# Transformer block on eight cores: a quarter of the attention turns done by 32x32 squares and DMA copies instead of TensorE

## The chip, the cores and the metric
One Trainium2 chip runs one program on its 8 NeuronCores at once. Each core takes 8 of the 64 sequences; the cores exchange nothing. The time is the device time of the slowest core, in microseconds (us). A profile shows one execution on its slowest core. PE is TensorE, PEld its weight loads, DVE VectorE, ACT ScalarE, POOL GpSimd, SP SyncE, and a q behind a name its queue.

## The reference
Two layers with different weights, each of self-attention, cross-attention and a gated feed-forward, on `x` (64 x 128 x 128) and a context (64 x 77 x 96), 16 heads of 64, float32:

```
x = attn(layernorm(x), layernorm(x), Wq1, Wk1, Wv1, Wo1, bo1) + x      # 128 keys
x = attn(layernorm(x), context,      Wq2, Wk2, Wv2, Wo2, bo2) + x      # 77 keys
h, gate = split(layernorm(x) @ Wff1 + bff1)
x = (h * gelu(gate)) @ Wff2 + bff2 + x
# attn: softmax(q @ k.T / 8) @ v for each head, then @ Wo + bo
```

## The kernel before
A core holds its 8 sequences ("batches") and all tiles in SBUF. Per head the products of the query and key weights are made once (items "p"); with the normed rows they give W (items "w"), and W with the rows of one batch the scores. V (items "v") is made per batch in two halves of 8 heads. Matmuls that need accuracy go as three matmuls of high and low parts (`three`, lines 503 to 507). Rows of x are normed and turned as items "x", the feed-forward's first product is items "a".

The work runs in software steps. In each attention a batch is cut into 4 units of 4 heads (`UPB`, `HG`), one new unit a step; unit k has its scores made in step k (L505 to L507 into `sc_ps`), its maximum taken on VectorE (L902), its exponentials on ScalarE a step later (L774, `probs`), its sums' reciprocals on VectorE (L926) and its normalization on GpSimd (L492). Three steps after the scores (`T_LAG`) TensorE turns the unit, four 128x128 transposes into the one bank `tr_ps` (`turn_probs`, L640), and ScalarE copies it to `pt` (`copy_turned`, L785), a ring of five units. Four steps after the scores of a batch's last unit (`PV_LAG`) TensorE weighs the values: 16 heads, each matmul issued as two, 32 in all, into the two banks `ot_ps` (`weigh_values`, L657). VectorE copies both banks to `ot` (L934). A step later (`Y_LAG`) TensorE projects `ot` with `wo_sb` (`project`, L670, 8 matmuls, issued as 16) into `y_ps`, which is the first of the `ot_ps` banks; VectorE adds the result to x (L863, the residual) and takes its row statistics.

So, within a batch, the step of a weighing holds scores, the turn of the next batch's first unit and the weighing; the next step scores, a turn and the projection; the two after it scores, a turn and V items. W items of the group of batches ahead lie between. What stands in which step is written in tables: `CROSS_W_AT` and the counts in `Plan`. All engines walk the same steps, each in its own program order, and wait for each other by semaphores: `turned` and `pt_s` between turn and copy, `pv` after each half of the weighing, `ot_s` after each copy of it, `y_half` after each half of the projection, `exps` for the exponentials. SyncE issues all DMAs in order: the loads at the start, then each later weight load behind a wait for the tile to be free.

Of the kernel before, what the change touches and what calls it, by code (L numbers as in the profile page):

```python
# [12 lines left out]
P = 128  # L13
# [38 lines left out]
class Attention:  # L52


    def __init__(self, n, group, keys, kv_dim, heads_per_item):
        self.n, self.G, self.J, self.E, self.HI = n, group, keys, kv_dim, heads_per_item
        self.JP = keys + keys % 2
        self.GJ = group * self.JP
        self.groups = B // group
        self.w_items = HEADS // heads_per_item  # L60


# [7 lines left out]
class Plan:  # L70
# [13 lines left out]
    def __init__(self):  # L84
# [10 lines left out]
        for L in range(LAYERS):  # L95
# [120 lines left out]
def block_kernel(nc, x_in, ctx_in, wqk, wv, wo, bo, par, w1, w2, out):  # L216
# [20 lines left out]
    with ctx:  # L237
# [37 lines left out]
        rrec = sb("rrec", [P, PRING, HG])  # L275
        pt = sb("pt", [P, TRING, HG * P])
        ot = sb("ot", [P, 2, CHUNKS // 2, P])
# [41 lines left out]
        scores, nmax_s, exps, recips, probs_normed = sem("scores"), sem("nmax_s"), sem("exps"), sem("recips"), sem("probs_normed")  # L319
        turned, pt_s = sem("turned"), sem("pt_s")  # L320

        pv, ot_s, y_half = sem("pv"), sem("ot_s"), sem("y_half")

# [13 lines left out]
        def hi_lo_count(it):  # L337

            return HI_NO[it] + 1
        HI_NO = {it: i for i, it in enumerate(it for it in no if it[0] in "pw")}  # L340

        def ff_y_ps(b):
# [15 lines left out]
        def resid_before(L, n, b):  # L358

            return residual_no(L, n, b) - B + 1  # L360

        @block.sync
        def _(sp):
# [28 lines left out]
            load_wo(0, 1)  # L392
            for L in range(LAYERS):

                sp.wait_ge(item_made, done("p", L, 0, 1, 1))
                load_raw(L, 1, 0)
                load_raw(L, 1, 1)

                splits_done(("wv", L, 0, 1))
                if L:  # L400
                    sp.wait_ge(ff_y, L * B)
                load_wv(L, 1)
                if L:

                    sp.wait_ge(y_half, 2 * att_batch(L, 0, 0))
                    load_wo(L, 1)

                sp.wait_ge(item_made, done("p", L, 1, 1, 1))
                sp.dma_start(raw_f, w1[L]).then_inc(f1_in, 16)
                if L + 1 < LAYERS:  # L410
                    splits_done(("wv", L, 1, 1))
                    load_wv(L + 1, 0)

                    sp.wait_ge(y_half, 2 * att_batch(L, 1, 0))
                    load_wo(L + 1, 0)

                    splits_done(("f1", L, 0, 1))
                    load_raw(L + 1, 0, 0)
                    load_raw(L + 1, 0, 1)
            STORES = (FG, B - 2, B)  # L420
# [81 lines left out]
        def _(pe):  # L502
# [128 lines left out]
            def turn_probs(L, n, b, q, k):  # L631
                J = PHASES[n].J
                pe.wait_ge(probs_normed, k + 1)
                if L and n == 0 and b == 0 and q == 0:
                    pe.wait_ge(resid, residual_no(L - 1, 2, B - 1) + 1)
                if k:

                    pe.wait_ge(pt_s, k)
                for t in range(HG):
                    ins = nc.tensor.transpose(tr_ps[0:J, t * P:(t + 1) * P], probs[:, k % PRING, t, 0:J], ident[:])  # L640
                ins.then_inc(turned, 1)

            def weigh_values(L, n, b, q, k):

                J, ab, R = PHASES[n].J, att_batch(L, n, b), residual_no(L, n, b)
                pe.wait_ge(pt_s, k + 1)
                pe.wait_ge(ot_s, 2 * ab)
                if R:

                    pe.wait_ge(resid, R)  # L650
                if (n, b) == (0, 0):
                    pe.wait_ge(item_out, done("p", L, 0, 1, 1))
                pe.wait_ge(item_out, done("v", L, n, b, 1))
                for half in range(2):
                    for h in range(half * HEADS // 2, (half + 1) * HEADS // 2):
                        u, t, col = k - UPB + 1 + h // HG, h % HG, h % (HEADS // 2) // 2 * P
                        ins = nc.tensor.matmul(ot_ps[half][DH * (h % 2):DH * (h % 2) + DH, col:col + P],  # L657
                                               v_sb[0:J, ab % VRING, h * DH:(h + 1) * DH],
                                               pt[0:J, u % TRING, t * P:(t + 1) * P], start=True, stop=True)
                    ins.then_inc(pv, 1)  # L660

            def project(L, n, b, q, k):
# [3 lines left out]
                for half in range(2):  # L666
                    pe.wait_ge(ot_s, 2 * ab + half + 1)
                    for ch in range(CHUNKS // 2):
                        c = half * CHUNKS // 2 + ch
                        ins = nc.tensor.matmul(y_ps[:, 0:P], ot[:, half, ch, :], wo_sb[:, n, c, :], start=(c == 0), stop=(c == CHUNKS - 1))  # L670
                    ins.then_inc(y_half, 1)

            def ff_project(L, b, chunks=range(FC)):
                if b == 0 and L == 0:
                    pe.wait_ge(f2_in, 16)
                if chunks[0] == 0 and (b >= FG or b % 2 == 0):

                    if b < FG:
                        pe.wait_ge(*((pt_s, (L + 1) * LAYER_UNITS) if b == 0 else (ot_s, (L + 1) * LAYER_UNITS // 2)))
                    else:  # L680
# [15 lines left out]
            for S in STEPS:  # L696
# [6 lines left out]
                unit = unit_at(S - T_LAG)  # L703
                if unit:
                    turn_probs(*unit)
# [27 lines left out]
        def _(act):  # L733
# [34 lines left out]
            def exponentials(L, n, b, q, k):  # L768
                ph = PHASES[n]
                act.wait_ge(nmax_s, k + 1)  # L770
                if k >= PRING:
                    act.wait_ge(turned, k - PRING + 1)
                for t in range(HG):
# [5 lines left out]
            def copy_turned(L, n, b, q, k):  # L779
                J = PHASES[n].J  # L780
                act.wait_ge(turned, k + 1)
                if k >= TRING:

                    act.wait_ge(pv, (k - TRING) // 2 + 1)
                nc.scalar.copy(pt[0:J, k % TRING, :], tr_ps[0:J, :]).then_inc(pt_s, 1)  # L785

            for S in STEPS:
# [9 lines left out]
                unit = unit_at(S - T_LAG)  # L797
                if unit:
                    copy_turned(*unit)
                for it in plan.late.get(S - 1, []) + plan.rest.get(S, []):  # L800
                    item_hi(it)

        @block.vector
        def _(dve):
# [65 lines left out]
            def row_moments(X):  # L870
# [24 lines left out]
            for S in STEPS:  # L895
# [27 lines left out]
                if unit:  # L923
                    k = unit[4]
                    dve.wait_ge(exps, k + 1)
                    nc.vector.reciprocal(rrec[:, k % PRING, :], rsum[:, k % PRING, :]).then_inc(recips, 1)  # L926
                unit = unit_at(S - PV_LAG)
                if unit and unit[3] == UPB - 1:
                    ab = att_batch(*unit[:3])
                    for half in range(2):  # L930
                        dve.wait_ge(pv, 2 * ab + half + 1)
                        if ab:
                            dve.wait_ge(y_half, 2 * (ab - 1) + half + 1)
                        nc.vector.tensor_copy(ot[:, half, :, :], ot_ps[half][:].rearrange("p (c n) -> p c n", n=P)).then_inc(ot_s, 1)  # L934
                unit = unit_at(S - Y_LAG)
                last_rows = unit and unit[3] == UPB - 1

# [78 lines left out]
```

## Time and profile before

| | us |
|---|---|
| median of 3 runs (lowest to highest) | 452.29 (452.08 to 452.39) |
| the profiled execution | 452.26 |
| its span, slowest core (all cores) | 450.5 (449.2 to 450.5) |
| TensorE busy, of the span | 438.4 (97%) |
| ScalarE | 332.3 (74%) |
| VectorE | 320.3 (71%) |
| GpSimd | 171.4 (38%) |

The granted TensorE clock was 1.000 on all cores. The busy time says how long an engine had at least one instruction in flight; TensorE's matmuls overlap, so their single durations add up to more. The chain of waits is followed back from the last instruction: its pieces are what the end of the program hung on. Start times in the timeline are microseconds from the span's start.

### The profile page before, as it was taken

How to read it: one execution, taken by the hardware profiler on the slowest of the kernel's cores; microseconds unless marked ns; L12 is line 12 of the kernel's file. 1: busy time of each engine (PE TensorE's matmuls, PEld its weight loads, DVE VectorE, ACT ScalarE, POOL GpSimd, SP SyncE). 2: the span in 40 equal slices, each digit the busy share in tenths (PEclk: the TensorE clock that was granted, in tenths of full speed). 3: DMA queues.
4: the chain of work that ended last, by engine and by line, in shares of the span. 5: the costliest groups of instructions: out<-in, count | busy, mean ns of one | idle time of the engine just before them, and what ended most of it. 6: DMA issues, size and time to landing. Idle time of an engine off the chain costs nothing.

```text
span 450.5 us, 10660 instructions; the slowest of 8 cores (449.2 to 450.5 us)
## 1 busy us (share of the span) xinstructions
PE 438.4 (97%) x3702; PEld 392.4 (87%) x3702; DVE 320.3 (71%) x780; ACT 332.3 (74%) x1343; POOL 171.4 (38%) x220
## 2 busy tenths in 40 slices
PE   8999999999999999999999999999999999999997
PEld 8878898888998997888988889898899899888897
DVE  3979687687767666765779776768876776676564
ACT  2787888778888877875368978787888788676722
POOL 2445643432324553431222545333423334434320
PEclk9999999999999999999999999999999999999999
DMA  7910000003001002000022000000100000000001
GB/s 202 265 37 0 2 2 1 0 3 95 1 10 39 2 2 95 1 1 2 1 83 82 1 2 1 1 1 2 49 1 2 1 2 2 0 2 1 1 1 48
DMA packets 4661, 11.81 MB, mean 26 GB/s; under 512 B 1344, under 2 KB 1856, under 8 KB 4608
## 3 DMA queue, kind: packets, MB, share of 16 engines
q1 hardware_dynamic: 4608, 11.13, 8.2%
q8 instruction: 30, 0.49, 0.4%
q14 instruction: 23, 0.19, 0.1%
HBM read 10.61 MB, written 0.52 MB: 25 GB/s over the span
## 4 chain that ended last, share of the span: by engine, by line
PE 86%; DVE 5%; ACT 5%; issue 2%; POOL 1%; ACTq 0%; POOLq 0%; DVEq 0%
PE ot_ps L657 13%; PE ot_ps L670 12%; PE tr_ps L640 11%; PE it_ps L505 9%; PE it_ps L507 8%; PE it_ps L506 8%; PE sc_ps L505 7%; PE sc_ps L506 5%; PE sc_ps L507 5%; ACT probs L774 3%; PE tr_ps L685 2%; PE ot_ps L685 2%; PE it_ps L525 1%; PE it_ps L563 1%; DVE xn L891 1%
## 5 line engine op out<-in xcount | busy, mean ns | idle before, releaser
L492 POOL TENSOR_TENSOR probs<-probs,rrec 128x308 f32<-128x308 f32 (+1 forms) x128 | 111.7, 873 | 213.2 <-DVE rrec L926 213.0
L774 ACT ACTIVATE probs<-sc_ps,nmax 128x128 f32<-128x128 f32 (+1 forms) x512 | 171.4, 357 | 6.4 <-DVE nmax L902 6.1
L774 ACT ACTIVATION_READ_ACCUMULATOR probs<-sc_ps,nmax 128x1 f32 x512 | 110.3, 215 | 0.0
L785 ACT COPY pt<-tr_ps 77x512 f32<-77x512 f32 (+1 forms) x128 | 75.7, 591 | 40.8 <-PE tr_ps L640 40.4
L821 DVE TENSOR_TENSOR w_lo<-it_ps,w_hi 128x312 fp32r<-128x312 f32 (+1 forms) x128 | 73.5, 584 | 28.8 <-ACT w_hi L748 27.4
L748 ACT CAST w_hi<-it_ps 128x312 fp32r<-128x312 f32 (+1 forms) x128 | 64.2, 506 | 30.8 <-PE it_ps L507 27.8
L902 DVE TENSOR_REDUCE nmax<-sc_ps 128x4 f32<-128x308 f32 (+1 forms) x128 | 73.5, 575 | 7.3 <-PE sc_ps L507 6.0
L640 PE MATMUL tr_ps<-ident,probs 128*128 128x128 f32 (+1 forms) x512 | 77.3, 273 | 0.2
L640 PEld LDWEIGHTS tr_ps<-ident,probs 128*128 128x128 f32 (+1 forms) x512 | 62.8, 143 | 8.5 <-issue 1.0
L657 PE MATMUL ot_ps<-pt,v_sb 128*64 128x128 f32 (+1 forms) x1024 | 63.0, 276 | 0.0
L670 PE MATMUL ot_ps<-wo_sb,ot 128*128 128x128 f32 x512 | 62.4, 275 | 0.0
L657 PEld LDWEIGHTS ot_ps<-pt,v_sb 128*64 128x64 f32 (+1 forms) x1024 | 55.2, 137 | 5.7 <-issue 5.7
L670 PEld LDWEIGHTS ot_ps<-wo_sb,ot 128*128 128x128 f32 x512 | 59.7, 192 | 0.0
L505 PE MATMUL sc_ps<-w_hi,xt_hi 128*128 128x312 f32 (+1 forms) x128 | 52.2, 408 | 4.6 <-ACT probs L774 3.8
L934 DVE COPY ot<-ot_ps 128x512 f32<-128x512 f32 x64 | 42.9, 685 | 11.1 <-PE ot_ps L657 10.6
L830 DVE COPY v_sb<-it_ps 128x512 f32<-128x512 f32 (+1 forms) x64 | 43.4, 681 | 3.0 <-PE it_ps L507 1.6
L506 PE MATMUL sc_ps<-w_lo,xt_hi 128*128 128x312 f32 (+1 forms) x128 | 45.0, 352 | 0.0
L507 PE MATMUL sc_ps<-w_hi,xt_lo 128*128 128x312 f32 (+1 forms) x128 | 44.9, 351 | 0.0
L505 PE MATMUL it_ps<-xt_hi,a_hi 128*128 128x256 f32 x128 | 38.5, 301 | 2.0 <-DVE xt_lo L854 0.9
L507 PE MATMUL it_ps<-xt_hi,a_lo 128*128 128x256 f32 x128 | 36.1, 282 | 0.0
L506 PE MATMUL it_ps<-xt_lo,a_hi 128*128 128x256 f32 x128 | 36.0, 281 | 0.0
L505 PEld LDWEIGHTS sc_ps<-w_hi,xt_hi 128*128 128x128 f32 x128 | 24.1, 189 | 13.4 <-ACT probs L774 6.1
(96 smaller groups left out, 699.3 us busy)
## 6 DMA issues: line engine op xcount, KB each, us to landing
raw<-in_wqk SPq DMA_DIRECT2D x4, 512.0 KB, 5.4
wo_sb<-in_wo SPq DMA_DIRECT2D x4, 512.0 KB, 7.4
raw<-in_wqk SPq DMA_DIRECT2D x4, 448.0 KB, 7.8
hid<-in_wv SPq DMA_DIRECT2D x2, 512.0 KB, 6.7
raw<-in_w SPq DMA_DIRECT2D x2, 512.0 KB, 4.0
hid<-in_wv SPq DMA_DIRECT2D x2, 384.0 KB, 6.8
f_sb<-in_w SPq DMA_DIRECT2D x1, 512.0 KB, 12.3
bo_bc<-in_bo SPq DMA_DIRECT2D x1, 384.0 KB, 10.2
```

Source lines behind the costliest of these rows:

```text
L492: nc.gpsimd.tensor_tensor(pr, pr, rrec[:, k % PRING, :].unsqueeze(2).to_broadcast([P, HG, J]), ALU.mult).then_inc(probs_normed, 1)
L505: nc.tensor.matmul(out_, l_hi, r_hi, start=True, stop=False)
L506: nc.tensor.matmul(out_, l_hi, r_lo, start=False, stop=False)
L507: return nc.tensor.matmul(out_, l_lo, r_hi, start=False, stop=True)
L640: ins = nc.tensor.transpose(tr_ps[0:J, t * P:(t + 1) * P], probs[:, k % PRING, t, 0:J], ident[:])
L657: ins = nc.tensor.matmul(ot_ps[half][DH * (h % 2):DH * (h % 2) + DH, col:col + P], v_sb[0:J, ab % VRING, h * DH:(h + 1) * DH], pt[0:J, u % ...
L670: ins = nc.tensor.matmul(y_ps[:, 0:P], ot[:, half, ch, :], wo_sb[:, n, c, :], start=(c == 0), stop=(c == CHUNKS - 1))
L748: nc.scalar.copy(w_hi[:, w_slot(g), cols], src[:, 0:ph.HI * ph.GJ]).then_inc(item_hi_s, 1)
L774: ins = nc.scalar.activation(probs[:, k % PRING, t, 0:ph.J], sc_ps[k % 2][:, t * ph.JP:t * ph.JP + ph.J], ACT.Exp, bias=nmax[:, k % PRING, ...
L785: nc.scalar.copy(pt[0:J, k % TRING, :], tr_ps[0:J, :]).then_inc(pt_s, 1)
L821: nc.vector.tensor_tensor(w_lo[:, w_slot(g), cols], src[:, 0:ph.HI * ph.GJ], w_hi[:, w_slot(g), cols].bitcast(F32), ALU.subtract).then_inc ...
L902: nc.vector.tensor_reduce(nmax[:, k % PRING, :], sc_ps[k % 2][:, 0:HG * ph.JP].rearrange("p (h j) -> p h j", h=HG)[:, :, 0:ph.J], AX.X, AL ...
```

## The change
- `turn_squares`: of each batch the first unit (4 heads) is no longer turned by TensorE. VectorE transposes its 32x32 squares in place of that, one instruction for all squares, from `probs` to `sq`, in the step where TensorE turned it. A square then holds the right numbers, but squares lie in the wrong place. SyncE moves them (`move_squares`) from `sq` to `pt_sq`, 32 rows of 512 bytes each: 16 DMAs of 16 KB a batch in self-attention, 12 in cross-attention (8 of them, and 4 of 16 rows). It does that when VectorE has made the squares and TensorE has finished the weighing of the batch before, which reads the same `pt_sq`. The weighing waits for all moves, and VectorE's next squares too. `pt` now holds three units.
- The weighed values' first half is copied to `ot` by ScalarE (`copy_weighed`), the second still by VectorE, with a semaphore for each half.
- In cross-attention the projection of all batches but the last is cut in two (`in_two_steps`): the first half in its step, the second a step later. Residual and statistics follow it.
- In cross-attention both V halves of a batch stand in one step, the one ahead of a weighing; in self-attention one W item moves two steps on, and in cross-attention the second group's W items lie one or two to a step.
- SyncE's later weight loads are put into the same steps, between the moves.

```diff
+BY_SQUARES = 1
+BY_PE = UPB - BY_SQUARES
-VRING, PRING, TRING = 2, 4, 5
+VRING, PRING = 2, 4
+SQUARE, SQUARES = 32, 4
...
-              2 * [2] + 2 * [5] + 2 * [6] + 3 * [9] + 3 * [10] + 2 * [13] + 2 * [14])
+              [2, 3, 4, 4, 5, 5, 6, 7, 8, 8, 9, 9, 10, 11, 12, 13])
...
-                for s, count in enumerate((0, 0, 3, 1, 0, 2, 2, 0)):
+                for s, count in enumerate((0, 0, 3, 1, 0, 1, 2, 1)):
...
-                        late = half if n or b % 2 else 0
+                        late = 1 if n else half if b % 2 else 0
...
+def in_two_steps(n, b):
+    return n == 1 and b < B - 1
...
+        def copy_weighed(engine, copy, ab, half):
+            engine.wait_ge(pv, 2 * ab + HALF_NO[half] + 1)
+            if ab:
+                engine.wait_ge(y_half, 2 * (ab - 1) + half + 1)
+            copy(ot[:, half, :, :], ot_ps[half][:].rearrange("p (c n) -> p c n", n=P)).then_inc(ot_s[half], 1)
...
+            def move_squares(L, n, b):
+                ab = att_batch(L, n, b)
+                sp.wait_ge(squares_turned, (ab + 1) * BY_SQUARES)
+                if ab:
+                    sp.wait_ge(pv, 2 * ab)
+                for j in range(PHASES[n].squares):
+                    rows = min(SQUARE, (PHASES[n].J - j * SQUARE + 15) // 16 * 16)
+                    for i in range(SQUARES):
+                        sp.dma_start(pt_sq[j * SQUARE:j * SQUARE + rows, i], sq[i * SQUARE:i * SQUARE + rows, j]).then_inc(moved, 16)
...
                 for half in range(2):
+                    if half == 0:
+                        pe.wait_ge(moved, moved_by(ab))
                     for h in range(half * HEADS // 2, (half + 1) * HEADS // 2):
-                        u, t, col = k - UPB + 1 + h // HG, h % HG, h % (HEADS // 2) // 2 * P
+                        u, t, col = h // HG, h % HG, h % (HEADS // 2) // 2 * P
+                        turned_h = pt_sq[0:J, :, h, :] if u < BY_SQUARES else pt[0:J, u - BY_SQUARES, t * P:(t + 1) * P]
...
                 if unit and unit[3] == UPB - 1 and not closing:
-                    project(*unit)
+                    project(*unit, range(1 if in_two_steps(*unit[1:3]) else 2))
+                halved = unit_at(S - Y_LAG - 1)
+                if halved and halved[3] == UPB - 1 and in_two_steps(*halved[1:3]):
+                    project(*halved, (1,))
...
+            def turn_squares(L, n, b, q, k):
+                ab, squares = att_batch(L, n, b), PHASES[n].squares
+                dve.wait_ge(probs_normed, k + 1)
+                if q == 0 and ab:
+                    dve.wait_ge(moved, moved_by(ab - 1))
+                nc.vector.transpose(sq[:, 0:squares, HG * q:HG * (q + 1), :].rearrange("p j t c -> p t j c"),
+                                    probs[:, k % PRING, :, 0:squares * SQUARE].rearrange("p t (j c) -> p t j c", c=SQUARE)
+                                    ).then_inc(squares_turned, 1)
```

How this stands in the program. First TensorE, one late batch of cross-attention, from a weighing (`ot_ps<-pt,v_sb`) over the projection (`ot_ps<-wo_sb,ot`) and V (`it_ps<-wv_hi,c_hi`) to the next scores, before; L505 to L507 with `sc_ps` are scores, L640 turns:

```order
L640 MATMUL tr_ps<-ident,probs 77x128 x4
L657 MATMUL ot_ps<-pt,v_sb 64x128 x16
L505 MATMUL sc_ps<-w_hi,xt_hi 128x312
L506 MATMUL sc_ps<-w_lo,xt_hi 128x312
L507 MATMUL sc_ps<-w_hi,xt_lo 128x312
L640 MATMUL tr_ps<-ident,probs 77x128 x4
L670 MATMUL ot_ps<-wo_sb,ot 128x128 x8
L505 MATMUL sc_ps<-w_hi,xt_hi 128x312
L506 MATMUL sc_ps<-w_lo,xt_hi 128x312
L507 MATMUL sc_ps<-w_hi,xt_lo 128x312
L505 MATMUL it_ps<-wv_hi,c_hi 77x512
L506 MATMUL it_ps<-wv_lo,c_hi 77x512
```

and the same place after (L711 weighs, L690 turns, L723 projects):

```order
L711 MATMUL ot_ps<-pt_sq,v_sb 64x128 x4
L711 MATMUL ot_ps<-pt,v_sb 64x128 x12
L555 MATMUL sc_ps<-w_hi,xt_hi 128x312
L556 MATMUL sc_ps<-w_lo,xt_hi 128x312
L557 MATMUL sc_ps<-w_hi,xt_lo 128x312
L690 MATMUL tr_ps<-ident,probs 77x128 x4
L723 MATMUL ot_ps<-wo_sb,ot 128x128 x4
L555 MATMUL sc_ps<-w_hi,xt_hi 128x312
L556 MATMUL sc_ps<-w_lo,xt_hi 128x312
L557 MATMUL sc_ps<-w_hi,xt_lo 128x312
L690 MATMUL tr_ps<-ident,probs 77x128 x4
L723 MATMUL ot_ps<-wo_sb,ot 128x128 x4
```

The turn ahead of the weighing is gone, four of the weighing's matmuls read `pt_sq`, the second half of the projection stands behind the next turn, and V has moved on.

SyncE, the middle of the first layer, before: the loads of the feed-forward, V and projection weights and of the next layer's query and key weights.

```order
L409 DMA raw<-in_w 128x1024
L369 DMA hid<-in_wv 128x1024
L375 DMA wo_sb<-in_wo 128x1024
L366 DMA raw<-in_wqk 128x1024 x2
L366 DMA raw<-in_wqk 128x896 x2
```

and after:

```order
L456 DMA raw<-in_w 128x1024
L404 DMA hid<-in_wv 128x1024
L437 DMA pt_sq<-sq 32x128 x24
L437 DMA pt_sq<-sq 16x128 x4
L437 DMA pt_sq<-sq 32x128 x8
L437 DMA pt_sq<-sq 16x128 x4
L437 DMA pt_sq<-sq 32x128 x8
L437 DMA pt_sq<-sq 16x128 x4
L410 DMA wo_sb<-in_wo 128x1024
L437 DMA pt_sq<-sq 32x128 x8
L437 DMA pt_sq<-sq 16x128 x4
L401 DMA raw<-in_wqk 128x1024 x2
```

Each load now stands behind the moves of earlier batches and ahead of those of later ones.

## Rows read from the trace of the kernel before

**Rows 1.** The page: busy us (share of the span) and instructions:

```profile
PE 438.4 (97%) x3702; PEld 392.4 (87%) x3702; DVE 320.3 (71%) x780; ACT 332.3 (74%) x1343; POOL 171.4 (38%) x220
```

**Rows 2.** The page: the chain that ended last, shares by engine:

```profile
PE 86%; DVE 5%; ACT 5%; issue 2%; POOL 1%; ACTq 0%; POOLq 0%; DVEq 0%
```

**Rows 3.** Chain in order of time, self-attention: start, us, what:

```profile
62.80 0.44 PE tr_ps L640 x4
63.23 1.90 PE ot_ps L657 x32
```

**Rows 4.** The same chain, one late cross-attention batch, layer 1:

```profile
392.76 0.34 PE sc_ps L505
...
393.83 1.79 PE ot_ps L670 x16
395.62 0.15 PE sc_ps L505
...
396.06 0.23 PE it_ps L505
...
396.75 0.45 PE tr_ps L640 x4
...
397.93 0.89 ACT probs L774 x6
...
399.09 0.41 PE sc_ps L505
```

**Rows 5.** Waits, 348 to 433 us: us, times, longest:

```profile
PEld sc_ps L505 <- ACT probs L774: 1.7, 3, 0.6
PEld ot_ps L657 <- issue: 1.6, 9, 0.4
```

**Rows 6.** Timeline of PE, weighings of layer 0: start us, us, what:

```profile
37.25 1.97 PE L657 MATMUL ot_ps<-pt,v_sb 128*64 128x128 f32 x32
...
117.96 1.97 PE L657 MATMUL ot_ps<-pt,v_sb 128*64 128x128 f32 x32
...
128.91 1.97 PE L657 MATMUL ot_ps<-pt,v_sb 128*64 128x128 f32 x32
...
140.42 1.97 PE L657 MATMUL ot_ps<-pt,v_sb 77*64 77x128 f32 x32
...
162.29 1.97 PE L657 MATMUL ot_ps<-pt,v_sb 77*64 77x128 f32 x32
...
200.39 1.97 PE L657 MATMUL ot_ps<-pt,v_sb 77*64 77x128 f32 x32
...
211.37 1.97 PE L657 MATMUL ot_ps<-pt,v_sb 77*64 77x128 f32 x32
```

**Rows 7.** Timeline of SP, program's start: issues:

```profile
1.63 0.43 SPq L382 DMA_DIRECT2D par_sb<-in_par  x1
...
3.52 0.74 SPq L372 DMA_DIRECT2D x<-in_x  x1
...
5.73 0.66 SPq L390 DMA_DIRECT2D hid<-in_ctx  x1
```

**Rows 8.** DMA issues: count, KB each, us from issue to landing:

```profile
out_y<-x SPq DMA_DIRECT2D x2, 128.0 KB, 1.9
```

**Rows 9.** Groups by line and form: busy us, mean ns, idle before:

```profile
L934 DVE COPY ot<-ot_ps 128x512 f32<-128x512 f32 x64 | 42.9, 685 | 11.1 <-PE ot_ps L657 10.6
...
L785 ACT COPY pt<-tr_ps 128x512 f32<-128x512 f32 x64 | 38.2, 596 | 13.2 <-PE tr_ps L640 12.9
...
L506 PE MATMUL sc_ps<-w_lo,xt_hi 128*128 128x512 f32 x64 | 25.3, 395 | 0.0
...
L506 PE MATMUL it_ps<-wv_lo,xt_hi 128*128 128x512 f32 x32 | 12.6, 393 | 0.0
...
L459 POOL TENSOR_TENSOR x<-x,bo_bc 128x512 f32<-128x512 f32 x6 | 7.7, 1278 | 0.0
...
L854 DVE TENSOR_TENSOR xt_lo<-xn,xt_hi 128x512 fp32r<-128x512 f32 x6 | 4.2, 692 | 4.5 <-ACT xt_hi L753 4.5
```

More of the change, by code:

```diff
@@ L60, in __init__ @@
         self.w_items = HEADS // heads_per_item
+        self.squares = -(-keys // SQUARE)
 SELF = Attention(0, 2, P, P, 2)
@@ L319, in block_kernel @@
         scores, nmax_s, exps, recips, probs_normed = sem("scores"), sem("nmax_s"), sem("exps"), sem("recips"), sem("probs_normed")
-        turned, pt_s = sem("turned"), sem("pt_s")
-        pv, ot_s, y_half = sem("pv"), sem("ot_s"), sem("y_half")
+        turned, pt_s, squares_turned, moved = sem("turned"), sem("pt_s"), sem("squares_turned"), sem("moved")
+        pv, y_half = sem("pv"), sem("y_half")
+        ot_s = [sem(f"ot_s{i}") for i in range(2)]
         gate, gelu, ff_y = sem("gate"), sem("gelu"), sem("ff_y")
@@ L340, in block_kernel, with turned_by_pe, wait_probs_free, moved_by @@
         HI_NO = {it: i for i, it in enumerate(it for it in no if it[0] in "pw")}
+        def turned_by_pe(k):
+            return k // UPB * BY_PE + max(0, k % UPB + 1 - BY_SQUARES)
+        def wait_probs_free(engine, k):
+            if k % UPB < BY_SQUARES:
+                engine.wait_ge(squares_turned, k // UPB * BY_SQUARES + k % UPB + 1)
+            else:
+                engine.wait_ge(turned, turned_by_pe(k))
+        def moved_by(ab):
+            return 16 * SQUARES * sum(PHASES[bb // B % 2].squares for bb in range(ab + 1))
         def ff_y_ps(b):
@@ new lines, in _ @@
+            for S in STEPS:
+                L, T = divmod(S, PERIOD)
+                if L < LAYERS and S >= 0:
+                    if T == 0:
+                        sp.wait_ge(item_made, done("p", L, 0, 1, 1))
+                        load_raw(L, 1, 0)
+                        load_raw(L, 1, 1)
+                    if T == 2:
+                        splits_done(("wv", L, 0, 1))
+                        if L:
+                            sp.wait_ge(ff_y, L * B)
+                        load_wv(L, 1)
+                    if T == 3 and L:
+                        sp.wait_ge(y_half, 2 * att_batch(L, 0, 0))
+                        load_wo(L, 1)
+                    if T == 28:
+                        sp.wait_ge(item_made, done("p", L, 1, 1, 1))
+                        sp.dma_start(raw_f, w1[L]).then_inc(f1_in, 16)
+                    if T == 28 and L + 1 < LAYERS:
+                        splits_done(("wv", L, 1, 1))
+                        load_wv(L + 1, 0)
+                    if T == UNITS + 12 and L + 1 < LAYERS:
+                        sp.wait_ge(y_half, 2 * att_batch(L, 1, 0))
+                        load_wo(L + 1, 0)
+                    if T == UNITS + 19 and L + 1 < LAYERS:
+                        splits_done(("f1", L, 0, 1))
+                        load_raw(L + 1, 0, 0)
+                        load_raw(L + 1, 0, 1)
+                unit = unit_at(S - T_LAG)
+                if unit and unit[3] == BY_SQUARES - 1:
+                    move_squares(*unit[:3])
@@ L645, in weigh_values @@
                 J, ab, R = PHASES[n].J, att_batch(L, n, b), residual_no(L, n, b)
-                pe.wait_ge(pt_s, k + 1)
-                pe.wait_ge(ot_s, 2 * ab)
+                pe.wait_ge(pt_s, turned_by_pe(k))
+                for half in range(2):
+                    pe.wait_ge(ot_s[half], ab)
                 if R:
@@ L665, in project @@
                     pe.wait_ge(wo_in, 16 * (2 * L + n + 1))
-                for half in range(2):
-                    pe.wait_ge(ot_s, 2 * ab + half + 1)
+                for half in halves:
+                    pe.wait_ge(ot_s[half], ab + 1)
                     for ch in range(CHUNKS // 2):
@@ L703, in _ @@
                 unit = unit_at(S - T_LAG)
-                if unit:
+                if unit and unit[3] >= BY_SQUARES:
                     turn_probs(*unit)
@@ L771, in exponentials @@
                 if k >= PRING:
-                    act.wait_ge(turned, k - PRING + 1)
+                    wait_probs_free(act, k - PRING)
                 for t in range(HG):
@@ L780, in copy_turned @@
                 J = PHASES[n].J
[L781 to L785, printed above, removed]
+                act.wait_ge(turned, turned_by_pe(k))
+                if k >= UPB:
+                    act.wait_ge(pv, 2 * att_batch(L, n, b))
+                nc.scalar.copy(pt[0:J, q - BY_SQUARES, :], tr_ps[0:J, :]).then_inc(pt_s, 1)
             for S in STEPS:
@@ L797, in _ @@
                 unit = unit_at(S - T_LAG)
-                if unit:
+                if unit and unit[3] >= BY_SQUARES:
                     copy_turned(*unit)
-                for it in plan.late.get(S - 1, []) + plan.rest.get(S, []):
+                unit = unit_at(S - PV_LAG)
+                late = plan.late.get(S - 1, []) + plan.rest.get(S, [])
+                if unit and unit[3] == UPB - 1:
+                    copy_weighed(act, nc.scalar.copy, att_batch(*unit[:3]), 0)
+                for it in late:
                     item_hi(it)
@@ L926, in _ @@
                     nc.vector.reciprocal(rrec[:, k % PRING, :], rsum[:, k % PRING, :]).then_inc(recips, 1)
+                unit = unit_at(S - T_LAG)
+                if unit and unit[3] < BY_SQUARES:
+                    turn_squares(*unit)
                 unit = unit_at(S - PV_LAG)
                 if unit and unit[3] == UPB - 1:
[L929 to L934, printed above, removed]
+                    copy_weighed(dve, nc.vector.tensor_copy, att_batch(*unit[:3]), 1)
                 unit = unit_at(S - Y_LAG)
-                last_rows = unit and unit[3] == UPB - 1
+                last_rows = unit and unit[3] == UPB - 1 and not in_two_steps(*unit[1:3])
+                if not last_rows:
+                    unit = unit_at(S - Y_LAG - 1)
+                    last_rows = unit and unit[3] == UPB - 1 and in_two_steps(*unit[1:3])
                 def close_batch():
```

39 lines of the change are left out of this document (10 added, 29 removed).

## Prediction

> **What bounds the kernel now.** I read the busy times first. TensorE is busy 438.4 of the 450.5 us span, ScalarE 332.3, VectorE 320.3, GpSimd 171.4 [rows 1]. A busy TensorE need not be a bound TensorE, so the chain of waits comes next: 86% of it is TensorE, 5% each VectorE and ScalarE, 2% issue [rows 2]. The chain in order of time shows how pure that is. In self-attention it goes from the four turning matmuls (0.44 us) straight into the weighing (1.90 us), with nothing between [rows 3]. In the later batches of cross-attention there is one hole in each batch: behind the turn of one step the chain goes over to ScalarE's exponentials (0.89 us of `probs`), and TensorE's scores start only after it [rows 4]. In the cross window of the second layer TensorE's own weight loads (PEld) stood still 1.7 us in 3 waits for that [rows 5]. So less work on TensorE should shorten the time nearly one to one, as long as nothing else becomes later.
>
> **The pace of the batches.** One weighing per batch starts at the times in [rows 6]. From the first to the seventh self batch they stand (117.96 - 37.25) / 6 = 13.5 us apart; the last self batch comes after 10.95. In cross-attention the eight starts from 140.42 to 211.37 span 70.95 us; the four intervals between 162.29 and 200.39 are 38.1 / 4 = 9.5 us each. The second layer repeats these within 0.4 us. I use them as the yardstick for the new round trip below.
>
> **The change part by part.**
>
> *Turns taken from TensorE.* 32 units lose four matmuls each. On the chain they stand with 0.44 or 0.45 us [rows 3, 4], with the part of the engine's own hand-over in it. Four matmuls' own streaming can't be under four of the weighing's, 4 x 1.90 / 32 = 0.24. I take 0.42 us, near the rows of the same instruction. The first batch of each layer stands in the filling of the pipeline, where TensorE waits anyway, so 30 count: 30 x 0.42 = 12.6 us (bounds 30 x 0.24 = 7.2 and 32 x 0.44 = 14.1).
>
> *The hole in cross-attention.* Now each of the four steps of a late cross batch has something like the same TensorE work: weighing; turn and half a projection; turn and half a projection; turn and two V halves. Before, the step with the projection took 395.62 - 392.76 = 2.9 us from scores to scores, and the two after it (turn and one V half of 3 x 0.23 each) 399.09 - 395.62 = 3.5 together, with the hole in them [rows 4]: too short for ScalarE's exponentials. Half a projection is 1.79 / 2 = 0.9, so the step with the first half becomes 2.0, and the two after it 3.5 + 0.9 less the hole, 3.9: the first about 1.8, the second, with both V halves, 2.1. ScalarE needs 0.89 x 8 / 6 = 1.2 for a unit's exponentials (six of the eight pieces take 0.89) and 0.6 for a copy in each. I take 0.5 us for each of the four late intervals, so 8 x 0.5 = 4.0 us over two layers (bounds 0, and 1.0 each). Against it stand 14 projections now cut in two: a second group of waits ahead of TensorE's work. The gap of that kind ahead of the weighing is 1.6 / 9 = 0.18 us [rows 5]; I take 0.1, so 1.4 us back (bounds 0 and 2.5).
>
> *The copies and the turn by squares.* ScalarE loses 32 copies of turned probabilities (0.59) and gains 32 of weighed values, of the same size and also out of PSUM: nothing. VectorE loses 32 copies of 0.685 and gains 32 block transposes of 512 columns; the nearest row without PSUM and of the same size takes 0.692 [rows 9], so nothing either. The bounds are 0.59 (ScalarE on the same size) and 1.28 (GpSimd's addition of the same size): at the upper one VectorE has 19 us more, is still at (320 + 19) / 440 = 77%, and the transpose stands ahead of a copy that waits for TensorE. I keep it at nothing. Should that cover be gone, what is late next is the maximum of the next step and with it ScalarE.
> The Trainium skill (VectorE: DVE Perf Modes, Rules for kernel authors) speaks against this: for a 128x128 transpose it says to use TensorE, and gives VectorE only those of 32x32. By it the squares are not a transpose until the DMAs have moved them, and the price is the next part.
>
> *Weighing from squares.* Eight of a batch's 32 weighing matmuls now stream runs of 32 numbers. Score matmuls already stream four pieces a group and take 395 ns for 512 columns against 393 for V's unbroken ones [rows 9]: nothing. Were 32-number runs at half rate, it would be 8 x 0.06 x 32 = 15 us.
>
> *The copies by DMA, which are the risk.* A batch's squares go by 16 (self) or 12 (cross) transfers on SyncE's queue, issued one by one. SyncE waits for the squares and for the weighing of the batch before (it reads the same tile), and TensorE's next weighing waits for all of them. So one weighing start to the next can't be shorter than: weighing 1.90, waking 0.1, the issues ahead of the last, its landing. The issues at the program's start are (3.52 - 1.63) / 4 = 0.47 us apart, whatever their size; the deeper pattern `in_ctx` took 0.66 [rows 7]. The landing nearest in kind (out of SBUF, 128 KB) takes 1.9 [rows 8]. Cross: 1.90 + 0.1 + 11 x 0.47 + 1.9 = 9.1 us. Self: 1.90 + 0.1 + 15 x 0.47 + 1.9 = 10.95 us.
> Against the intervals: self has some 13 us, free; only the last self batch would be at 10.5, so it pays 0.45, twice: 0.9 us. In cross the four late intervals would be 9.5 - 0.42 - 0.5, about 8.5, and are held at 9.1: 8 x 0.57 = 4.6 us. The others (over 10) are free. VectorE's next squares wait for the same moves; behind them on VectorE stand the copy of the second weighed half and the next maximum, but where the moves are late TensorE waits for them too and weighs for 1.9 us meanwhile, so that wait adds nothing of its own. Behind the waiting SyncE stand the weight loads, which now come later than before, when they waited for nothing else; each is wanted several steps later, and its cost is nothing. The two loads of the last third of layer 0's cross half go ahead of one batch's squares and delay them by two issues (0.9 us) at most.
> The Trainium skill (DMA: Bandwidth & Descriptors, Issuing engines are not separate DMA queues) says that the sequencer's time to start a DMA is usually small beside the DMA itself. By this the round trip would be 3.9 us and bind nowhere; the rows say 5.2 of 9.1 us is issuing, since these transfers are of 16 KB. I go by the rows.
>
> *Even W products* (one a step in place of pairs) and self-attention's moved item touch intervals over 10 us, where the chain is TensorE's: nothing, at best a few tenths.
>
> **Sum.** The profiled execution took 452.26 us, the median is 452.29; they are one number here. 452.26 - 12.6 - 4.0 + 1.4 + 0.9 + 4.6 = 442.6 us. I predict **442.5**.
>
> **Rivals.**
> 1. *The round trip is hidden.* If issues are 0.42 us apart or less, or landing takes 1.3, cross comes under 8.5 and nothing binds: 442.6 - 5.5 = 437.1 us. For it: these transfers have 32 rows or 16, all in [rows 7] have 96 to 128. Against it: the small `par` transfer took its 0.43 like the big ones.
> 2. *The gain is eaten.* At a cross round trip of 10.0 us (issues 0.55 apart, or landing 2.8) the late intervals cost 8 x 0.93 = 7.4 more and the last self batches 2.1 more: 442.6 + 9.5 = 452.1, no change. Half-rate streaming gives 457 by another way.
> 3. *The round trip sets the pace, slower.* The place is SyncE's queue between two weighings; past 10.0 us in cross the kernel is slower than before. With the 0.66 of `in_ctx` cross is 2.0 + 7.3 + 1.9 = 11.2 and self 13.8: per layer 7 x 11.2 - 70.95 = +7.5 less 0.3 for the batch between, and in self 6 x 13.8 + 14.2 - 91.66 = +5.4; two layers: +25, so 477 us. For it: the pattern here is also cut in many rows. Against it: 0.66 was for 768 rows, here 32.
> 4. *The change does not do what it says*: TensorE waits for a busy VectorE or ScalarE in place of its turns. The average shares (74% and 71%) speak against it; it would leave 446 to 451 us.
>
> **How the numbers follow.** Forecast (439.5 to 446) 0.48; rival 1 (435.5 to 439.5) 0.22; rival 4 0.05; rival 2 0.10; rival 3 (and the streaming) 0.15. The range must leave out no more than 0.2: from 435.5, which takes in the upper bound of the turns, to 452. About 0.2% is what a measurement of this kernel can tell from no change. Faster by more: 0.48 + 0.22 + 0.05 = 0.75; within: 0.10; slower: 0.15.
>
> **What would show it.** Weighings in the late cross batches 9.1 us apart, with TensorE idle ahead of the first weighing matmul and a DMA `pt_sq` named as what ended it; issues of `pt_sq` 0.47 apart; no wait for ScalarE's `probs` ahead of cross scores; self intervals 0.4 shorter. TensorE idle elsewhere, a transpose on VectorE near 1.3 us, or weighing matmuls on `pt_sq` slower than those on `pt` would make the prediction wrong.

## The result, and the profile after

The changed kernel is slower: 507.6 us (506.2 to 508.6) against 452.3 us before, a ratio of 1.122 (95% interval 1.119 to 1.125). The forecast was 442.5 us, faster. One of the four executions of a later run (a quarter of the moves on GpSimd) had one die at a granted clock of 0.82 and took 492 us; it is left out of that run's time, 440.0 us, which the expectation after it names as 440.4.

The page of the changed kernel, core 0, span 504.4 us: busy times, the granted clock in 40 slices, the chain that ended last by engine and by line, the weighing matmuls that read the squares, and the moves.

```profile
PE 451.0 (89%) x3574; PEld 404.3 (80%) x3574; DVE 316.6 (63%) x780; ACT 333.5 (66%) x1343; POOL 171.4 (34%) x220
...
PEclk9997999999989897797999999899998898888999
...
PE 38%; SPq 37%; DMA 10%; issue 6%; DVE 5%; ACT 3%; POOL 0%; DVEq 0%
SPq L437 36%; PE ot_ps L711 13%; DMA pt_sq<-sq 9%; PE ot_ps L723 4%; PE it_ps L555 3%; PE tr_ps L690 3%; PE it_ps L557 3%; PE it_ps L556 2%; PE sc_ps L555 2%; PE sc_ps L557 2%; PE sc_ps L556 2%; PE tr_ps L738 1%; DMA x<-in_x 1%; PE ot_ps L738 1%; DVE w_lo L881 1%
...
L711 PE MATMUL ot_ps<-pt_sq,v_sb 128*64 128x128 f32 (+1 forms) x256 | 22.6, 297 | 41.8 <-DMA pt_sq<-sq 41.5
...
pt_sq<-sq SPq DMA_DIRECT2D x384, 16.0 KB, 1.8
```

TensorE did 451.0 us of work in a longer span; its share fell from 97% [rows 1] to 89%. The chain was 86% TensorE [rows 2] and is now 38% TensorE, 37% SyncE's queue and 10% DMA: of ten microseconds of the program almost five hang on the moves (L437 is `move_squares`). The weighing's first matmuls stood idle 41.5 us for a DMA. The granted clock, 1.000 before, falls to 0.7 in 4 of the 40 slices and to 0.8 in 9.

What one move costs, from all instructions of L437 (durations are least, median, most, in ns), who waited for them, and their landing:

```profile
L437 SPq DMA_DIRECT2D pt_sq<-sq x448: 507/591/1597, 29.1 to 481.3; - x150
...
  PE ot_ps L711: 41.5, 23
  DVE sq L950: 17.4, 11
...
DMA to landing us min/median/max: 1.7/1.8/3.1
```

One issue takes 0.591 us, not 0.43. Next the chain in order of time in self-attention (start, us, what), the last moves before a weighing:

```profile
80.64 0.59 SPq L437
...
81.28 0.59 SPq L437
...
81.91 1.81 DMA pt_sq<-sq
83.72 0.14 issue
83.86 1.97 PE ot_ps L711 x32
```

Start to start the issues are 0.63 us apart, the last lands after 1.81, and 0.14 later the weighing starts. This is the loop of the third rival, closed in most batches: weighing, 16 issues, landing, weighing. And two batches of cross-attention, in the chain again:

```profile
188.58 3.52 PE ot_ps L711 x32
...
193.36 1.40 SPq L437
...
194.80 0.59 SPq L437
...
199.24 0.59 SPq L437
...
199.87 1.75 DMA pt_sq<-sq
...
201.75 2.33 PE ot_ps L711 x25
```

The first weighing takes 3.52 us where it took 1.90 before [rows 3]: the granted clock fell to its half level (1.2 GHz) after TensorE had stood 2.63 us for the moves. The same stretch in windows (from and to, length, busy time of each engine; the granted clock stands behind POOL's):

```profile
188.50:190.00 1.50, 1.42 (x16) 1.45 (x18) 0.58 (x1) 0.00 (x0) 0.00 (x0) 0.60 0.37 115
190.00:191.50 1.50, 1.50 (x18) 1.50 (x16) 0.00 (x0) 1.08 (x5) 0.00 (x0) 0.50 1.05 309
```

One issue took 1.40 us in place of 0.59. The weighings around it in the timeline of TensorE (idle before them in brackets) are 10.9 to 12.6 us apart; the same three intervals were 11.4, 10.5 and 9.4 us before:

```profile
154.02 0.66 PE L711 MATMUL ot_ps<-pt_sq,v_sb 77*64 77x128 f32 x8
...
166.62 0.66 PE L711 MATMUL ot_ps<-pt_sq,v_sb 77*64 77x128 f32 x8 [1.60 <-DMA pt_sq<-sq]
...
177.56 0.66 PE L711 MATMUL ot_ps<-pt_sq,v_sb 77*64 77x128 f32 x8
...
188.58 0.94 PE L711 MATMUL ot_ps<-pt_sq,v_sb 77*64 77x128 f32 x8 [2.63 <-DMA pt_sq<-sq]
```

### The profile page after: what moved, and what is told of

It reads as the page before. It is cut to its first block, busy times and chain, and to the rows that moved or that the text cites. A ratio compares the mean times of both kernels' runs of the same rounds, so it can differ in the third digit from the quotient of the medians.

```text
span 504.4 us, 10886 instructions; the slowest of 8 cores (496.0 to 504.4 us)
## 1 busy us (share of the span) xinstructions
PE 451.0 (89%) x3574; PEld 404.3 (80%) x3574; DVE 316.6 (63%) x780; ACT 333.5 (66%) x1343; POOL 171.4 (34%) x220
## 3 DMA queue, kind: packets, MB, share of 16 engines
q1 hardware_dynamic: 25088, 17.98, 13.4%
## 4 chain that ended last, share of the span: by engine, by line
PE 38%; SPq 37%; DMA 10%; issue 6%; DVE 5%; ACT 3%; POOL 0%; DVEq 0%
SPq L437 36%; PE ot_ps L711 13%; DMA pt_sq<-sq 9%; PE ot_ps L723 4%; PE it_ps L555 3%; PE tr_ps L690 3%; PE it_ps L557 3%; PE it_ps L556 2%; PE sc_ps L555 2%; PE sc_ps L557 2%; PE sc_ps L556 2%; PE tr_ps L738 1%; DMA x<-in_x 1%; PE ot_ps L738 1%; DVE w_lo L881 1%
## 5 line engine op out<-in xcount | busy, mean ns | idle before, releaser
L841 ACT COPY pt<-tr_ps 128x512 f32<-128x512 f32 (+1 forms) x96 | 57.0, 593 | 37.0 <-PE tr_ps L690 36.4
L723 PE MATMUL ot_ps<-wo_sb,ot 128*128 128x128 f32 x512 | 69.4, 288 | 0.0
L723 PEld LDWEIGHTS ot_ps<-wo_sb,ot 128*128 128x128 f32 x512 | 66.1, 205 | 0.0
L690 PE MATMUL tr_ps<-ident,probs 128*128 128x128 f32 (+1 forms) x384 | 62.3, 288 | 0.0
L711 PE MATMUL ot_ps<-pt_sq,v_sb 128*64 128x128 f32 (+1 forms) x256 | 22.6, 297 | 41.8 <-DMA pt_sq<-sq 41.5
L394 ACT COPY ot<-ot_ps 128x512 f32<-128x512 f32 x32 | 18.8, 586 | 61.2 <-PE ot_ps L711 61.2
L711 PE MATMUL ot_ps<-pt,v_sb 128*64 128x128 f32 (+1 forms) x768 | 58.5, 309 | 0.0
L690 PEld LDWEIGHTS tr_ps<-ident,probs 128*128 128x128 f32 (+1 forms) x384 | 52.1, 155 | 5.4 <-issue 0.4
L711 PEld LDWEIGHTS ot_ps<-pt_sq,v_sb 128*64 128x64 f32 (+1 forms) x256 | 14.9, 142 | 48.6 <-issue 48.5
L711 PEld LDWEIGHTS ot_ps<-pt,v_sb 128*64 128x64 f32 (+1 forms) x768 | 52.8, 158 | 0.0
L394 DVE COPY ot<-ot_ps 128x512 f32<-128x512 f32 x32 | 22.0, 686 | 37.8 <-PE ot_ps L711 37.8
```

## The experiments

Three theories. **Round trip**: SyncE's issues and the landing between two weighings set the pace (rival 3 of the prediction, at a higher price). **Order**: the new places of projection, V and W starve another engine. **Work**: the transposes, the copies on ScalarE, the matmuls on short runs, or the bytes that the moves carry.

### One part at a time

Only the order of steps (projection in two steps, V together, W one by one), on the kernel before:

```diff
...
-                        late = half if n or b % 2 else 0
+                        late = 1 if n else half if b % 2 else 0
...
-                    project(*unit)
+                    project(*unit, range(1 if in_two_steps(*unit[1:3]) else 2))
...
```

> The kernel before with only the projection in two steps, V's halves together and the W products one by one; all turns stay on TensorE and both copies of weighed values on VectorE. Theory (the round trip of SyncE's moves between two weighings made the loss): this part is harmless and takes the hole ahead of cross-attention's scores, 452.3 - 4.0 + 1.4, so 448 to 451 us. Rival (the new order of steps starves ScalarE or VectorE and makes the loss): over 470 us.

Measured: 448.5 us, ratio 0.992 (0.9905 to 0.994), faster than the kernel before. Its timeline, two weighings of late cross-attention:

```profile
162.91 1.97 PE L662 MATMUL ot_ps<-pt,v_sb 77*64 77x128 f32 x32
...
171.68 1.97 PE L662 MATMUL ot_ps<-pt,v_sb 77*64 77x128 f32 x32
```

They are 8.77 us apart. Before, the first of the two started at 162.29 [rows 6], 9.44 us ahead of this one:

```profile
171.73 1.97 PE L657 MATMUL ot_ps<-pt,v_sb 77*64 77x128 f32 x32
```

The wait of TensorE's weight loads for the exponentials, 1.7 us in the layer's cross window before [rows 5], is down to one of 0.3:

```profile
PEld sc_ps L510 <- ACT probs L782: 0.3, 1, 0.3
```

Only the squares, with their moves and ScalarE's half of the copies, and the tables of before:

```diff
...
-    return n == 1 and b < B - 1
+    return False
```

> The changed kernel with projection, V and W as they were before: only the squares, the moves and ScalarE's half of the copies. Theory (round trip): the whole loss is here, 503 to 515 us. Rival (order of steps): near 440 to 455 us.

Measured: 503.1 us, ratio 1.113 (1.108 to 1.117). The whole loss is with the squares; Order falls as its cause. The new order, which alone gained 3.6 us, costs 4.5 beside the moves (507.6 against 503.1); why was not looked into.

### The moves left out, and the moves made thin

One move a batch. The other moves are left out, so most of the squares' tile stays zero and the output is not right:

```diff
...
-                for j in range(PHASES[n].squares):
+                for j in range(1):
...
-                    for i in range(SQUARES):
+                    for i in range(1):
...
```

> The changed kernel with one move of 16 KB a batch in place of 16 or 12, the others are left out (a zeroed tile is read in their place). VectorE's transposes, ScalarE's copies and the matmuls on the squares' tile all stay. Theory (round trip): nothing binds any more, 435 to 441 us, and the granted clock is back at 1.00. Rival (matmuls on runs of 32 numbers, VectorE's transposes, or ScalarE's copies make the loss): over 480 us.

Measured: 434.2 us, ratio 0.960 (0.959 to 0.962), clock 1.00 on all cores. All of the work of the squares is still in it, 32 transposes, the copies on ScalarE and the matmuls on runs of 32 numbers, so the loss is in the moves. Weighings:

```profile
157.64 0.66 PE L717 MATMUL ot_ps<-pt_sq,v_sb 77*64 77x128 f32 x8
...
165.97 0.66 PE L717 MATMUL ot_ps<-pt_sq,v_sb 77*64 77x128 f32 x8
```

8.33 us apart against 8.77 with all turns on TensorE: 0.44 for one turn, what its rows had said.

As many moves, but each with 128 bytes a row in place of 512 (one head of four; the rest of the tile stays zero here too):

```diff
...
-sp.dma_start(pt_sq[j * SQUARE:j * SQUARE + rows, i], sq[i * SQUARE:i * SQUARE + rows, j]).then_inc(moved, 16)
+sp.dma_start(pt_sq[j * SQUARE:j * SQUARE + rows, i, 0], sq[i * SQUARE:i * SQUARE + rows, j, 0]).then_inc(moved, 16)
```

> The changed kernel with every move issued, but with one head's 32 numbers a row in place of four heads' (128 bytes in place of 512, the rest of the tile stays zero and is read so). As many issues, a quarter of the bytes. Theory (the issues on SyncE's sequencer, 0.63 us apart, and the landing of 1.8 us make the round trip): the same time as the changed kernel, 503 to 512 us. Rival (bytes: the traffic in SBUF or on the DMA engines): under 480 us.

Measured: 504.5 us, ratio 1.116 (1.113 to 1.119). A quarter of the bytes gives back 3 us of 55. It is the number of moves, not what they carry.

### Why an issue takes 0.59

Six groups of seven test transfers into one SBUF tile, on the kernel before:

```diff
...
+for rows, cols, from_hbm in ((32, P, 0), (16, P, 0), (P, P, 0), (32, P, 1), (P, P, 1), (32, 32, 0)):
+    for i in range(7):
+        fro = x_in[0:rows, i, :] if from_hbm else probe_in[P - rows:P, 0:cols]
+        sp.dma_start(probe_out[0:rows, i, 0:cols], fro).then_inc(probed, 16)
+    made += 7
+    sp.wait_ge(probed, 16 * made)
...
```

> The kernel before with six groups of seven test transfers on SyncE while it idles in the first layer, each group landed before the next: SBUF to SBUF with 32, 16 and 128 rows of 512 bytes, from HBM with 32 and 128 rows of 512 bytes, SBUF to SBUF with 32 rows of 128 bytes. The issue took 0.59 us plus 0.04 in the changed kernel and 0.43 for the loads before. If the kind of transfer (out of SBUF) sets it, the SBUF groups take 0.59 and the HBM groups 0.43, whatever the rows; if few rows make it long, the 128-row groups take 0.43 and those of 32 rows 0.59 from either source. The kernel's time stays at 452 us.

Measured: 452.2 us (one execution), and for the issues of the test transfers by their source (least, median, most, in ns):

```profile
L417 SPq DMA_DIRECT2D probe_out<-probe_in x28: 507/592/1810, 16.5 to 54.2; - x28
L417 SPq DMA_DIRECT2D probe_out<-in_x x14: 319/422/446, 40.5 to 47.6; - x14
```

28 issues out of SBUF, with 16, 32 and 128 rows, have a median of 0.592 us; 14 from HBM, with 32 and 128 rows, 0.422. With the destination the same, the rows do not decide it and the source does. But it is not the source alone. The kernel before has three transfers out of SBUF, its stores to HBM at the end, and their issues are short:

```profile
L425 SPq DMA_DIRECT2D out_y<-x x3: 332/338/351, 441.9 to 448.1; - x3
```

They stand alone on the queue, so what compares with them is the first issue of a test group behind its pause: 0.32 and 0.35 us from HBM to SBUF, and 0.51 to 0.56 from SBUF to SBUF. What the long issues share is that both ends lie in SBUF. The issues in [rows 7] from which the forecast took 0.47 were all loads from HBM, and the kernel before has no transfer from SBUF to SBUF whose row could have given the price.

### Where the wait stands

The four heads that read the squares are weighed last, and the wait with them:

```diff
...
-                for half in range(2):
-                    if half == 0:
-                        pe.wait_ge(moved, moved_by(ab))
-                    for h in range(half * HEADS // 2, (half + 1) * HEADS // 2):
+                for half in (1, 0):
+                    for h in (range(HEADS // 2, HEADS) if half else (*range(HG, HEADS // 2), *range(HG))):
+                        if h == 0:
+                            pe.wait_ge(moved, moved_by(ab))
...
```

> The changed kernel with the weighing in another order: the second eight heads first, then heads 4 to 7, and the four heads that read the squares last, with the wait for the moves only there. The moves still wait for the whole weighing before. Theory (round trip): the next weighing's wait stands 24 of 32 matmuls later, so the cycle is 0.5 + 0.1 + 15 x 0.63 + 1.8 + 0.1 = 12.0 us in self-attention, which then mostly fits, and 9.4 in cross, against 8.3 without moves: 16 x 1.0 over the 434 of one move, and something for the weight loads ahead of moves, 448 to 458 us. Rival (the issues themselves disturb other engines, or contention in SBUF): the order changes little, over 490 us.

Measured: 475.4 us, ratio 1.053 (1.048 to 1.057). It takes 32 us off, and misses its upper bound by 17. The chain shows why it can be more than the clean cycle:

```profile
181.58 0.68 PE ot_ps L711 x8
...
182.33 0.51 SPq L437
...
189.22 3.42 DMA pt_sq<-sq
...
192.69 0.66 PE ot_ps L711 x8
```

From the last squares' matmuls over 12 issues to the next start there are 192.69 - 181.58 = 11.1 us, where I had 9.4: the last move landed after 3.42 us instead of 1.8. Such a landing, or an issue of 1.4 to 1.9 us, comes now and then, and in a closed loop each is paid in full.

Two tiles for the moved squares in turn, so that the moves needn't wait for the weighing before:

```diff
...
-                if ab:
-                    sp.wait_ge(pv, 2 * ab)
+                if ab > 1:
+                    sp.wait_ge(pv, 2 * (ab - 1))
...
```

> The changed kernel with two tiles for the moved squares in turn, so that SyncE waits for the weighing before the last one and the moves start as soon as VectorE has made the squares. The cycle is then transpose 0.6, issues and landing, with VectorE's next squares waiting for the moves: 0.6 + 0.2 + 15 x 0.63 + 1.8 = 12.1 in self, which fits, and 0.6 + 0.2 + 11 x 0.63 + 1.8 = 9.5 in cross against 8.3. Theory: 450 to 462 us. Rival (it is not the wait for the weighing before): over 490.

Measured: 489.7 us, ratio 1.084 (1.079 to 1.089), 28 us over its upper bound. The wait for the weighing before is gone from the chain, and the squares themselves take its place:

```profile
187.19 1.97 PE ot_ps L711 x32
...
196.91 0.39 DVE nmax L972
...
197.38 0.47 DVE sq L950
...
197.88 0.51 SPq L437
```

VectorE makes the next squares 10.2 us after the weighing's start, behind the x rows and the next maximum. From there their own 0.5 us, 12 issues and a landing take 0.5 + 7.6 + 1.8 = 9.9 us, and the weighing that wants them stands only four steps on: it starts at 207.22, after a wait of 1.9 us. VectorE's squares after these waited for the same moves and came at 207.18, 9.8 us behind, so the loop over the one tile of squares (9.5 in the expectation) is closed there too. I had counted this loop and not the distance.

Both edits together, as in the two diffs above:

> Both of the last two edits: the squares' heads weighed last and two tiles for the moved squares. What remains is the cycle over VectorE's one tile of squares, 12.1 in self and 9.5 in cross, with 1.4 us more slack at each weighing. Theory: 440 to 452 us, about the kernel before or a little faster.

Measured: 474.8 us, ratio 1.049 (1.045 to 1.054): no better than the first alone, and 23 us over its upper bound. Its chain goes from squares over 12 issues and a landing to the next squares (170.82 to 181.05 us), 10.2 in place of the 9.5 counted, and two such landings in a row took 2.4 and 3.0 us.

### The clock

Filler matmuls ahead of the wait, 20 everywhere, then only where waits had been long:

```diff
                     if half == 0:
+                        keep_busy(20)
                         pe.wait_ge(moved, moved_by(ab))
```

> The changed kernel with 20 small matmuls on the identity (written to the bank that the weighing overwrites) ahead of TensorE's wait for the moves, so that it idles less there. The round trip is the same. If the fallen clock after the waits is a loss of its own (granted 0.83 in stretches of the cross halves, weighings of 3.5 in place of 1.9 us), the clock stays near 1.00 and the time falls by 10 us or more, to 480 to 498 us, though the fillers lengthen the weighing's path where no wait was. If the clock costs nothing beside the waits, the time stays at 505 to 515.

Measured: 529.8 us, ratio 1.171 (1.169 to 1.173), above both ranges of the expectation. The fillers took 2.18 us and the weighing behind them its old 1.90 (chain in order of time):

```profile
213.10 2.18 PE ot_ps L586 x20
215.28 1.90 PE ot_ps L712 x32
```

```diff
-                        keep_busy(20)
+                        keep_busy(16 if n and b > 1 else 24 if b in (0, B - 1) and not n else 0)
```

> The changed kernel with filler matmuls ahead of the wait for the moves only where the wait was long: 16 (1.8 us) in cross-attention from the third batch on, 24 (2.6 us) in the first and last self batch, none elsewhere. In the run with 20 everywhere the granted clock rose to 0.97 to 0.99, but 70 us of fillers were added and 30 us of waits filled, and the time rose by 22 us. If the fallen clock is a loss on top of the waits, filling only the long waits brings the time down, to 485 to 500 us, with a clock of 0.98. If the waits alone make the time, it stays at 505 to 512.

Measured: 506.3 us, ratio 1.119 (1.116 to 1.121), with the clock at 0.963 to 0.986 where the changed kernel had 0.936 to 0.959. A higher clock gained nothing that can be measured. The fillers cost TensorE time in batches that didn't wait so long, so this doesn't show that the clock is free.

### A quarter of the moves on another queue

```diff
...
+                unit = unit_at(S - T_LAG)
+                if unit and unit[3] == BY_SQUARES - 1:
+                    move_squares(pool, range(SQUARES - 1, SQUARES), moved_pool, *unit[:3])
...
```

with the squares weighed last:

> The changed kernel with the squares' heads weighed last and a quarter of the moves (those of the last 32 queries) issued by GpSimd in place of SyncE, behind its normalization in the same step. SyncE then has 12 or 9 issues between two weighings: 0.5 + 0.1 + 11 x 0.63 + 1.8 + 0.1 = 9.5 us in self and 7.6 in cross-attention, under the 12.8 and 8.3 of the run with one move. If GpSimd's issues cost about 1 us each, its 4 fit beside its work (171 us busy) and nothing binds: 434 to 442 us, faster than both kernels. If they cost 2 us or more, they hold up the normalization or land late, and the time is over 460.

Measured: 440.0 us, ratio 0.973 (0.971 to 0.975), faster than both kernels. Its page:

```profile
PE 424.6 (97%) x3574; PEld 378.8 (87%) x3574; DVE 313.2 (72%) x780; ACT 328.4 (75%) x1343; POOL 227.4 (52%) x332
...
PE 81%; ACT 4%; SPq 4%; DVE 4%; issue 3%; DMA 2%; POOL 1%; DVEq 0%; POOLq 0%; ACTq 0%
```

TensorE is back at 97% and 81% of the chain. The moves, by engine:

```profile
L407 SPq DMA_DIRECT2D pt_sq<-sq x336: 507/591/1767, 28.1 to 413.1; - x168
L407 POOL DMA_DIRECT2D pt_sq<-sq x112: 494/496/733, 28.5 to 409.6; - x112
...
  PE ot_ps L716: 2.1, 3
```

GpSimd's issues take 0.496 us, and TensorE's matmuls waited for the moves 2.1 us in all (its weight loads 2.8). With the weighing in its old order:

> The changed kernel with a quarter of the moves on GpSimd as in the last run, but the weighing in its old order, squares first with the wait for the moves ahead of all of it. SyncE's cycle from weighing to weighing is 1.90 + 0.1 + 11 x 0.63 + 1.8 + 0.14 = 10.9 us in self-attention (12.8 needed, free) and 1.90 + 0.1 + 8 x 0.63 + 1.8 + 0.14 = 9.0 in cross, against 8.3 needed in five intervals a layer. If the cycle's sum is right, the price over the run with both edits (440.4) is some 10 x 0.65 us: 443 to 450 us. If the order of the weighing was what helped, it is over 470.

Measured: 449.5 us, ratio 0.994 (0.991 to 0.996), at the upper end of what the sum gave. TensorE's wait for the moves:

```profile
PE ot_ps L716 <- DMA pt_sq<-sq: 12.7, 14, 2.4
```

Most late cross weighings stand 9.0 to 9.2 us apart, the 9.0 of the sum. So four issues less in a loop (three in cross-attention) take 507.6 to 449.5, the later wait 449.5 to 440.0.

## Why the prediction was wrong

*The step that failed* is the round trip's issue time, "0.47 us apart, whatever their size". The moves are issued 0.63 us apart. With that the cycles of the text become 1.97 + 0.1 + 15 x 0.634 + 1.8 + 0.14 = 13.5 us in self-attention (10.95 forecast; 13.4 measured where nothing came late) and 11.0 in cross (9.1 forecast; 10.8 measured). The self batches, "free" in the text, want 12.2 to 13.0 us each in the run with one move (one of them 14.1) and are held too. Taking for each batch the larger of its interval with one move and its measured cycle adds 17.3 us a layer, 34.6 in all, where the sum had 0.9 + 4.6 = 5.5: 434.2 + 34.6 = 469 us. By this term alone the sum turns from faster to slower. The 0.47 came from loads out of HBM, and two issues of the same rows, 0.74 and 0.66 us, already stood against one figure for all.

*What was not in the sum.* First, the distance from squares to weighing. No weighing holds up the moves of a layer's first batch, but its squares need 0.6 + 10.2 + 1.8 us and the weighing comes four steps later; it starts 5.1 us late in the first layer, and the interval that leads to it is 3.9 us longer in the second (41.51 against 36.44, 48.0 against 44.1). Together 9 us: 478. Second, in a closed loop TensorE has no reserve, and what comes late is paid in full. On the slowest core the intervals are 28 us longer than these cycles, and its trace says where: weighings at the fallen clock inside the loops (up to 3.7 us in place of 1.97) 8.6 us; three intervals that waited for no move, but ran in part at a granted clock of 0.5 to 0.84 behind a wait of 2.8 to 3.5 us, 7.4; long issues and late landings (up to 1.6 and 3.1 us) 8.5; squares that VectorE made only 2.4 to 3.5 us after the weighing's start, when SyncE stood ready, 3.6. So some 16 us stand at the fallen clock. Whether a higher clock alone would give them back is not shown: the fillers raised it and took TensorE's time themselves.

*Rival 3 was the right mechanism*, with its place, its point of decision (10.0 us in cross, 10.8 measured) and the right row in hand: the 0.66 us of `in_ctx` was close to the 0.63 that came, though it was a load from HBM, which the probe does not make long: the match was luck. Its price of 477 us was 31 too low, since neither of the two points above is in it. I gave it 0.15, since I took the issue time for a property of the number of rows. The rule of the Trainium skill on the sequencer's time (DMA: Bandwidth & Descriptors, Issuing engines are not separate DMA queues), that it is usually small beside the DMA, does not hold for these transfers: an issue is 0.59 of the 1.8 us from issue to landing, and 15 of them put 9.5 us ahead of the last.

*What held.* A turn on the chain is worth 0.42 us: 0.44 measured. The hole in cross-attention: 4.0 less 1.4, so 2.6 forecast, 3.6 us measured (452.1 to 448.5); the late intervals shrank by 0.6 to 0.7 in place of 0.5 less 0.1. The landing, 1.9 forecast, is 1.8. The copies and VectorE's transposes cost nothing beside TensorE, as the run with one move shows at 434.2, 3 us under rival 1's 437.1; a transpose takes 0.687 us, as the nearest row (0.692, [rows 9]) said:

```profile
L950 DVE STREAM_TRANSPOSE sq<-probs 128x512 f32<-128x512 f32 x16 | 11.0, 687 | 6.1 <-DMA pt_sq<-sq 6.1
```

The matmuls on runs of 32 numbers cost nothing. That VectorE's wait for the moves "adds nothing of its own" was not shown: it stood 17.4 us for them, beside TensorE's 41.5.

By the Trainium skill's rule (VectorE: DVE Perf Modes, Rules for kernel authors), a 128x128 transpose belongs on TensorE. The changed kernel bears it out at 507.6 us. With the moves on two queues and the squares weighed last the other way wins, 440.0 against 448.5 us for the same order of steps with TensorE's turns.

## What to carry to other kernels

Where work moves off the bound engine onto many small DMAs, count the issues on the sequencer, and take their time from a row with the same source and the same destination: here 0.59 us from SBUF to SBUF against 0.42 from HBM to SBUF. Where the trace has no such row, as here, a few test transfers give the figure before the change is built. Then write down each closed loop through the queue, and each distance in steps between what starts the DMAs and what waits for them, and compare them with the intervals that will remain after the gain, not with those of before. A second queue, and the dependent part placed last in its consumer, turned the same idea from 12% slower to 3% faster.

## What the runs showed of the hardware

An issue on SyncE's queue takes 0.591 us from SBUF to SBUF, with 16, 32 or 128 rows and with 128 or 512 bytes a row, and 0.422 from HBM to SBUF. Behind a pause of the queue the figures are 0.51 to 0.56 and 0.32 to 0.35, and 0.33 to 0.35 for stores from SBUF to HBM. On GpSimd's queue the same moves take 0.496 us. A move of 16 KB from SBUF to SBUF lands after 1.8 us, 4 KB after 1.7, and now and then one takes 2.4 to 4.3. VectorE turns 128x512 numbers in squares in 0.687 us. TensorE's clock, granted at 1.00 through the kernel before, fell to its half level (1.2 of 2.4 GHz) in stretches after TensorE had stood 1.5 to 5 us for the moves; it stayed at 1.00 in the run with one move and in the run with two queues and the squares weighed last, where it hardly waited.
